# A cross-attention kernel: when the next context is loaded, and where a step's side work stands

## The chip, the cores and the metric

The kernel runs on one core of a Trainium2 chip. The metric is the device time of one execution in microseconds. The core's engines work from queues of their own and meet through semaphores: TensorE (PE in the profile) multiplies, VectorE (DVE), ScalarE (ACT) and GpSimd (POOL) work on elements, SyncE (SP) issues transfers.

## The reference

Eight batches of 100 query rows of 128 numbers attend to 1444 context rows of 128 numbers, in 16 heads of width 64:

```
qh = x @ W_qs;  kh = ctx @ W_ks;  vh = ctx @ W_vs          (16 heads of 64)
attn = softmax(qh . kh / 8)                                per head, over 1444 context rows
out  = (attn . vh) @ fc_w + fc_b + x
y    = layernorm(out) * ln_g + ln_b
```

## The kernel before

The head's matrices are merged once: A = W_q W_k' per head, so that a query set (`q`) meets the raw context, and M = W_v fc_w, so that the raw context is averaged and projected behind it. The 16 heads times 100 rows of a batch are 1600 rows, cut in 13 tiles of 128. A batch is 13 steps, one a tile; the tiles form four groups (0 to 2, 3 to 5, 6 to 8, 9 to 12). Operands are split in a high and a low half, so that a product is three matmuls.

In step t TensorE computes, chunk by chunk (3 chunks of up to 512 context rows), the scores of tile t+1 (L524 to L526) and the transposes of the weights of tile t (L648, L650); then the step's side jobs; then some slots of the context product of the group before (L714 to L718). The third chunk's transposes wait for VectorE's low half of the first, since there are two transpose banks. VectorE takes the row maxima (L865, and L869 for the tile), and the low halves of the transposed weights (`wt_lo`, L990); ScalarE copies their high halves (`wt_hi`, L835), then takes the exponentials of the next tile (L753, L758), then works on the side jobs' results.

The side jobs (`SIDES`) are: transposes of the next batch's context in steps 5, 7 and 9 (`ctxT`, L532); the output projection of the batch before in step 4 (`proj`, L725); and in batches 0 to 3 the query sets of later batches (`Q`, L551 to L553): 16 for batches 1 to 3 in batch 0 (up to two a step from step 3), 16 for batches 4 to 7 in batches 1 to 3 (the last of them in their first steps: 1, 2, 3, 6, 8, 10; 0, 1, 2, 3, 6, 8; 0 to 3). `X` in step 0 of batch 1 (and at the end of step 2 of batch 0) transposes the rows of x for them. ScalarE writes a set's high half to a stage slot (L774) behind the exponentials of the same step, VectorE its low half (L875) in the middle of the next step, SyncE stores both to device memory (L399) and later loads a batch's queries from there (L412). There are three slots for the first sets and two for the second; ScalarE waits until the slot's last store has landed.

SyncE works through its own list in order, and a wait holds all behind it. In a batch before the last it first waits until GpSimd has split the running context (`ctx_lo_done`) and loads the next one over it (L364, L367). Then, step by step, it spreads a group's reciprocals in the group's last step (L386, L391, with a round trip through memory), stores queries (L399), and in steps 2, 5, 8 and 11 loads queries. GpSimd splits a chunk of a batch's context when the last product of the batch before has read the old halves, which is in steps 0 to 2.

Scores and side jobs share a ring of five banks, taken in turn; a job waits until what stood in its bank has been read out (`wait_for_bank`). In the first three steps of batch 0 (`LATE_STEPS`) banks are given by a list of their own.

Of the kernel before, what the change touches and what calls it, by code (L numbers as in the profile page):

```python
# [33 lines left out]
CHUNKS = 3  # L34
CS = SLOTS // CHUNKS
QG = 4
RING = 5
# [15 lines left out]
LOOP, LAST = 4, 5  # L53
# [11 lines left out]
def cross_attention(nc, x, ctx, w_q, w_k, w_v, fc_w, fc_b, ln_g, ln_b, out):  # L65
# [4 lines left out]
    TILES = -(-ROWS // P)  # L70
# [24 lines left out]
    def group_of(t):  # L95
        return next(g for g in range(NG) if t in GROUPS[g])
# [17 lines left out]
    def last_tile_of(n):  # L114
        return (QB * n + QB - 1) // P

    def set_of(n):
        return n // HEADS, n % HEADS
# [4 lines left out]
    def sides(kind, t):  # L123
        return SIDES[kind].get(t, [])

    def step_entries(kind, t):
        scores = [("s", t + 1, c) for c in range(CHUNKS)] if (kind, t) != (LAST, TILES - 1) else []
        return scores + [(what, t, n) for what, n in sides(kind, t)]


    bank_of = [{} for _ in range(LAST + 1)]
    for kind in range(1, LAST + 1):
        entries = [e for t in range(TILES) for e in step_entries(kind, t)]
        if kind == LAST:
            entries += [("s", TILES, c) for c in range(CHUNKS)]
        for i, e in enumerate(entries):
            bank_of[kind][e] = (i - len(entries)) % RING


    LAST_PROJ, LAST_PRODUCT = ("s", TILES, 0), ("s", TILES, 1)  # L140


# [11 lines left out]
    plain = [e for e in early + list(LATE.values()) if e[0] not in ("s", "q", "ctxT", "X")]  # L154


    first_bank = bank_of[0]
    first_bank.update(early_bank)
    for t in range(LATE_STEPS):
        for c in range(CHUNKS):  # L160
            n = CHUNKS * t + c
            first_bank["s", t + 1, c] = (0, 4, PV_BANK, 3)[n % 4]
            first_bank["t", t, c] = (T0_BANK, T1_BANK)[n % TBANKS]
            first_bank[LATE[t, c]] = (1, 2)[n % 2]
        assert not sides(0, t)
    entries = [e for t in range(LATE_STEPS, TILES) for e in step_entries(0, t)]
    for i, e in enumerate(entries):
        first_bank[e] = (i - len(entries)) % RING
    in_order = [list(banks) for banks in bank_of]


# [6 lines left out]
    def filled(e):  # L178
        return plain.index(e) + 1

    with ExitStack() as stack:
# [3 lines left out]
        def sem(name):  # L185
            return stack.enter_context(nc.semaphore(name))
# [92 lines left out]
        ctxT_ready, ctxT_hi_done, ctxT_lo_done = sem("ctxT_ready"), sem("ctxT_hi_done"), sem("ctxT_lo_done")  # L279
        ctx_hi_done, ctx_lo_done = sem("ctx_hi_done"), sem("ctx_lo_done")  # L280
# [82 lines left out]
        def load_ctx(sp, b):  # L363
            sp.dma_start(ctx_in[:, 0:FULL, :],  # L364
                         ctx[b, 0:P * FULL, :].rearrange("(p s) d -> p s d", s=FULL)).then_inc(ctx_loaded, 16)
            for copy in range(3):
                sp.dma_start(ctx_in[REST * copy:REST * copy + REST, FULL, :], ctx[b, P * FULL:K, :])\  # L367
                  .then_inc(ctx_loaded, 16)

        @block.sync  # L370
        def _(sp):
            sp.dma_start(w_in[:, 0:WHALF], w_q[:, 0:WHALF]).then_inc(wq_loaded[0], 16)
            sp.dma_start(x_in[:, :, :], x.rearrange("b q d -> q b d")).then_inc(x_loaded, 16)
            sp.dma_start(w_in[:, WHALF:], w_q[:, WHALF:]).then_inc(wq_loaded[1], 16)
            sp.dma_start(fc_in[:, :, :], fc_w.rearrange("(n p) d -> p n d", p=P)).then_inc(fc_loaded, 16)
            for n, row in enumerate((fc_b, ln_g, ln_b)):
                sp.dma_start(rows_in[:, n, :], row.rearrange("(a d) -> a d", a=1).broadcast_to([Q, P]))\
                  .then_inc(rows_loaded, 16)
            sp.wait_ge(start_filled, filled(("wqT", 1)))
            sp.dma_start(w_in[:, :], w_v).then_inc(wv_loaded, 16)  # L380

            def spread_reciprocals(b, g, first):

                n = len(GROUPS[g])
                sp.wait_ge(recip_ready, b * NG + g + 1)
                sp.dma_start(recip_line[g, 0:P * n].rearrange("(p t) -> p t", t=n),  # L386
                             recip[:, GROUPS[g].start:GROUPS[g].stop]).then_inc(recip_stored, 16)
                sp.wait_ge(recip_stored, b * 16 * NG + 16 * (g + 1))
                if not (first and g == 0):
                    sp.wait_ge(attended_done, b * NG + g)  # L390
                sp.dma_start(recip_rows[:, 0:P * n], recip_line[g:g + 1, 0:P * n].broadcast_to([P, P * n]))\  # L391
                  .then_inc(rows_spread, 16)

            def store_queries(n):

                i, h = set_of(n)
                sp.wait_ge(q_lo_done, QBLOCKS + n + 1)
                for store, part in zip((q_store_hi, q_store_lo), stage_of(n)):
                    sp.dma_start(store[SETS[i].start - 1:SETS[i].stop - 1, :, Q * h:Q * h + Q].rearrange("b p q -> p b q"),  # L399
                                 part.rearrange("p (b q) -> p b q", q=Q).bitcast(F32))\  # L400
                      .then_inc(q_stored[i][h % STAGES[i]], 16)

            def load_queries(b, n, kind):


                if kind in (1, LOOP):
                    for stored in stored_to(0 if kind == 1 else 1, QG * n + QG - 1):
                        sp.wait_ge(*stored)
                sp.wait_ge(scores_ready, (b - 1) * NC + CHUNKS * (last_tile_of(n) + 1))
                part = slice(QB * n, QB * n + QB)  # L410
                for store, q in ((q_store_hi, q_hi), (q_store_lo, q_lo)):
                    sp.dma_start(q[:, part].bitcast(F32), store[bass.ds(b - 1, 1), :, part].rearrange("b p q -> p (b q)"))\  # L412
                      .then_inc(q_loaded[n], 16)


            LOADS = {2: 0, 5: 1, 8: 2, 11: 3}
            FIRST_LOADS = {7: 0, 9: 1, 11: 2}

            def body(b, kind):
                if kind != LAST:  # L420
                    sp.wait_ge(ctx_lo_done, b * CHUNKS + CHUNKS)
                    sp.wait_ge(ctxT_ready, b * CHUNKS + CHUNKS)
                    load_ctx(sp, b + 1)
                for t in range(TILES):
                    if t == GROUPS[group_of(t)].stop - 1:
                        spread_reciprocals(b, group_of(t), kind == 0)
                    for what, n in sides(kind, t):
                        if what == "Q":
                            store_queries(n)
                    if (kind, t) == (1, 0):  # L430
                        load_queries(b, QBLOCKS - 1, 1)
                    if kind != LAST and t in (FIRST_LOADS if kind == 0 else LOADS):
                        load_queries(b + 1, (FIRST_LOADS if kind == 0 else LOADS)[t],
                                     1 if kind == 0 else LOOP if kind in (3, LOOP) else kind + 1)
            batches(sp, body)

            sp.wait_ge(result_ready, B - 1)
            sp.dma_start(out[0:B - 1].rearrange("b q d -> q b d"), z[:, 0:B - 1, :]).then_inc(stored, 16)
            sp.wait_ge(result_ready, B)
            sp.dma_start(out[B - 1], z[:, B - 1, :]).then_inc(stored, 16)  # L440
            sp.wait_ge(stored, 32)
# [71 lines left out]
        def _(pe):  # L513
# [104 lines left out]
            def body(b, kind):  # L618
# [70 lines left out]
                for t in range(TILES):  # L689
                    ahead = not (last and t == TILES - 1)  # L690
                    for c in range(CHUNKS):
                        if ahead:
                            next_scores(t, c)
                        elif c != 1:
                            if c == 0:
                                wait_for_bank(LAST_PROJ, b, kind)
                                pe.wait_ge(attended_done, b * NG + 2)
                            project_out(bank(LAST_PROJ, kind), *((0, 3) if c == 0 else (3, ready_heads(2))))
                        transpose_weights(t, c)
                        if first and t < LATE_STEPS:  # L700
                            start(LATE[t, c])
                        if not ahead:
                            context_product(t, c)
                    for what, n in sides(kind, t):
                        side(t, what, n)
                    if ahead:
                        context_product(t)

            def product(g, s, pv=pv):

# [359 lines left out]
```

## Time and profile before

| | |
|---|---|
| time, median of 3 runs | 696.11 us (694.26 to 696.66) |
| profiled execution | 696.35 us, span 694.6 us |
| busy: TensorE, its weight loads | 639.1, 567.9 us |
| busy: VectorE, ScalarE, GpSimd | 486.4, 438.4, 74.0 us |
| mean granted TensorE clock | 0.969 of full |
| DMA | 39.66 MB, 57 GB/s over the span |

Busy times overlap. TensorE's matmuls are pipelined, so its busy time says that it was not idle, not that it ran at its peak; the granted clock of a stretch says at which of its two levels (1.2 and 2.4 GHz) it ran: 1.00 is the upper all the time, 0.50 the lower. A wait is put down to the operation that ended it.

### The profile page before, as it was taken

The page shows a single profiled execution, that of the slowest core. Times are in us where ns is not written, and L with a number is a line of the kernel's source. Part 1 is how long each engine was busy: PE and PEld are TensorE (multiplying, and loading weights), DVE is VectorE, ACT ScalarE, POOL GpSimd, SP SyncE. Part 2 cuts the span into 40 slices and gives each one's busy share as a digit, 9 for nine tenths or more (in the row PEclk, how much of TensorE's full clock was granted, in tenths as well). Part 3 has the DMA queues.
Part 4 walks back from the last instruction along what each step waited for, and adds up shares of the span by engine and source line. Part 5 has one row for each costly group of instructions (what it writes and reads, how often), then busy time and mean ns, then how long its engine had stood idle before and what let it go on. Part 6 is the DMA issues. An engine that isn't in the chain of part 4 may idle for free.

```text
span 694.6 us, 11689 instructions
## 1 busy us (share of the span) xinstructions
PE 639.1 (92%) x3860; PEld 567.9 (82%) x3860; DVE 486.4 (70%) x1057; ACT 438.4 (63%) x1129; POOL 74.0 (11%) x93
## 2 busy tenths in 40 slices
PE   7988887988999499994999999999999999999997
PEld 6867766778988498884988898888988898889896
DVE  2765666655887458874588778777778768876884
ACT  2656556545776357763477666776677767775782
POOL 5310000130002100012000120013000400021000
PEclk8989999998999799998899999999999999999999
DMA  5202243333231332303312021111111021200101
GB/s 168 76 13 63 73 89 78 92 94 83 60 82 41 93 82 60 83 17 93 83 36 57 20 81 36 37 39 45 41 39 49 14 80 35 59 16 12 13 12 40
DMA packets 53043, 39.66 MB, mean 57 GB/s; under 512 B 36284, under 2 KB 50312, under 8 KB 53000
## 3 DMA queue, kind: packets, MB, share of 16 engines
q1 hardware_dynamic: 52424, 37.80, 21.7%
q10 hardware_dynamic: 576, 1.30, 0.6%
q8 instruction: 25, 0.41, 0.3%
q14 instruction: 18, 0.15, 0.1%
HBM read 27.15 MB, written 11.93 MB: 56 GB/s over the span
## 4 chain that ended last, share of the span: by engine, by line
PE 77%; DVE 10%; ACT 3%; DMA 3%; issue 3%; POOL 1%; SPq 1%; DVEq 0%; ACTq 0%; POOLq 0%
PE tbank L648 15%; PE pv L714 9%; PE pv L716 8%; PE pv L715 8%; PE ring L524 8%; PE ring L525 7%; PE ring L526 7%; PE ring L725 4%; DVE wt_lo L990 4%; DVE mx L865 4%; DMA q_store_lo<-stage 2%; ACT wt_hi L835 2%; PE ring L532 2%; PE tbank L650 1%; DMA x_in<-in_x_dram 1%
## 5 line engine op out<-in xcount | busy, mean ns | idle before, releaser
L835 ACT ACTIVATE wt_hi<-tbank 128x512 fp32r<-128x512 f32 (+1 forms) x312 | 181.4, 582 | 197.0 <-PE tbank L648 139.2
L865 DVE TENSOR_REDUCE mx<-ring 128x1 f32<-128x512 f32 (+1 forms) x309 | 193.7, 652 | 109.0 <-PE ring L526 108.6
L990 DVE TENSOR_TENSOR wt_lo<-tbank,wt_hi 128x512 fp32r<-128x512 f32 (+3 forms) x312 | 189.3, 620 | 58.7 <-ACT wt_hi L835 58.7
L648 PE MATMUL tbank<-ident,weights 128*128 128x128 f32 (+1 forms) x1144 | 179.0, 274 | 27.5 <-DVE wt_lo L990 27.0
L753 ACT ACTIVATE weights<-ring,neg_max 128x512 f32<-128x512 f32 (+1 forms) x309 | 200.4, 660 | 0.3
L648 PEld LDWEIGHTS tbank<-ident,weights 128*128 128x128 f32 (+1 forms) x1144 | 137.9, 141 | 75.7 <-issue 40.0
L524 PE MATMUL ring<-ctxT_hi,q_hi 128*128 128x512 f32 (+2 forms) x309 | 136.5, 442 | 3.4 <-DVE xT_lo L881 3.4
L714 PE MATMUL pv<-wt_hi,ctx_hi 128*128 128x384 f32 (+1 forms) x341 | 125.0, 367 | 0.0
L525 PE MATMUL ring<-ctxT_lo,q_hi 128*128 128x512 f32 (+2 forms) x309 | 118.7, 384 | 0.0
L526 PE MATMUL ring<-ctxT_hi,q_lo 128*128 128x512 f32 (+2 forms) x309 | 118.2, 383 | 0.0
L715 PE MATMUL pv<-wt_hi,ctx_lo 128*128 128x384 f32 (+1 forms) x341 | 117.7, 345 | 0.0
L716 PE MATMUL pv<-wt_lo,ctx_hi 128*128 128x384 f32 (+1 forms) x341 | 117.7, 345 | 0.0
L483 POOL TENSOR_TENSOR ctx_hi<-ctx_in,one 128x512 fp32r<-128x512 f32 (+1 forms) x24 | 23.2, 969 | 539.9 <-PE pv L716 511.4
L714 PEld LDWEIGHTS pv<-wt_hi,ctx_hi 128*128 128x128 f32 x341 | 65.0, 191 | 1.7
L526 PEld LDWEIGHTS ring<-ctxT_hi,q_lo 128*128 128x128 f32 x309 | 58.4, 189 | 9.5
L715 PEld LDWEIGHTS pv<-wt_hi,ctx_lo 128*128 128x128 f32 x341 | 65.1, 191 | 0.8
L716 PEld LDWEIGHTS pv<-wt_lo,ctx_hi 128*128 128x128 f32 x341 | 64.7, 190 | 1.2
L524 PEld LDWEIGHTS ring<-ctxT_hi,q_hi 128*128 128x128 f32 x309 | 58.9, 191 | 5.6 <-DVE xT_lo L881 3.6
L753 ACT ACTIVATION_READ_ACCUMULATOR weights<-ring,neg_max 128x1 f32 x309 | 62.6, 203 | 0.0
L525 PEld LDWEIGHTS ring<-ctxT_lo,q_hi 128*128 128x128 f32 x309 | 59.4, 192 | 0.4
L758 ACT ACTIVATE weights<-ring,neg_max 128x72 f32<-128x72 f32 x103 | 33.8, 328 | 0.0
L774 ACT ACTIVATE stage<-ring 128x300 fp32r<-128x300 f32 (+1 forms) x32 | 14.8, 478 | 30.1 <-DMA q_store_lo<-stage 30.1
(121 smaller groups left out, 492.4 us busy)
## 6 DMA issues: line engine op xcount, KB each, us to landing
q_hi<-q_store_hi SPq DMA_DIRECT2D x28, 200.0 KB, 3.7
q_lo<-q_store_lo SPq DMA_DIRECT2D x28, 200.0 KB, 3.9
ctx_in<-in_ctx_dram SPq DMA_DIRECT2D x7, 704.0 KB
recip_rows<-recip_line SPq DMA_DIRECT2D x24, 192.0 KB, 4.1
q_store_hi<-stage SPq DMA_DIRECT2D x16, 200.0 KB, 3.7
q_store_lo<-stage SPq DMA_DIRECT2D x16, 200.0 KB, 4.3
q_store_hi<-stage SPq DMA_DIRECT2D x16, 150.0 KB, 2.8
q_store_lo<-stage SPq DMA_DIRECT2D x16, 150.0 KB, 3.1
```

What stands on the lines that cost most here:

```text
L524: pe.matmul(o, q_hi[:, lhs], ctxT_hi[:, parity, keys], start=True, stop=False)
L525: pe.matmul(o, q_hi[:, lhs], ctxT_lo[:, parity, keys], start=False, stop=False)
L526: pe.matmul(o, q_lo[:, lhs], ctxT_hi[:, parity, keys], start=False, stop=True).then_inc(scores_ready, 1)
L648: done = pe.transpose(dst[:, i, 0:r], weights[0:r, t % 2, keys_of(s)], ident[0:r, 0:r])
L714: pe.matmul(pv[:, 0:w], ctx_hi[:, s, :], hi, start=(s == 0), stop=False)
L715: pe.matmul(pv[:, 0:w], ctx_lo[:, s, :], hi, start=False, stop=False)
L716: done = pe.matmul(pv[:, 0:w], ctx_hi[:, s, :], lo, start=False, stop=False)
L753: done = act.activation(weights[:, t % 2, START[c]:START[c] + WIDTH[c]], src[:, 0:WIDTH[c]], ACT.Exp, bias=neg_max[:, t:t + 1], accum_out= ...
L758: done = act.activation(weights[:, t % 2, K:K + 2 * REST].rearrange("p (a k) -> p a k", a=2), again.broadcast_to([P, 2, REST]), ACT.Exp, b ...
L835: act.activation(wt_hi[g % 2][:, CS * c:CS * c + CS, at:at + r], tbank[k % TBANKS][:, :, 0:r], ACT.Copy).then_inc(wt_hi_done, 1)
L865: dve.tensor_reduce(mx[:, t, c:c + 1], src[:, 0:WIDTH[c]], AX.X, ALU.max).then_inc(chunk_max, 1)
L990: done = dve.tensor_tensor(wt_lo[g % 2][:, part, at:at + r], tbank[k % TBANKS][:, 0:n, 0:r], wt_hi[g % 2][:, part, at:at + r].bitcast(F32) ...
```

## The change

Three edits. SyncE's wait and load of the next context move from the head of a batch to step 3, ahead of that step's own work. TensorE's side jobs of a step come behind the step's context product. The order in which banks of the ring are taken changes (`TURN`) and is counted on from batch 0.

```diff
-    bank_of = [{} for _ in range(LAST + 1)]
-    for kind in range(1, LAST + 1):
-        entries = [e for t in range(TILES) for e in step_entries(kind, t)]
-        if kind == LAST:
-            entries += [("s", TILES, c) for c in range(CHUNKS)]
-        for i, e in enumerate(entries):
-            bank_of[kind][e] = (i - len(entries)) % RING
...
+    bank_of = [{} for _ in range(LAST + 1)]
     first_bank = bank_of[0]
...
+    TURN = [4, 2, 3, 0, 1]
     entries = [e for t in range(LATE_STEPS, TILES) for e in step_entries(0, t)]
+    ends = len(entries)
     for i, e in enumerate(entries):
-        first_bank[e] = (i - len(entries)) % RING
+        first_bank[e] = TURN[i % RING]
+    for kind in range(1, LAST + 1):
+        entries = [e for t in range(TILES) for e in step_entries(kind, t)]
+        if kind == LAST:
+            entries += [("s", TILES, c) for c in range(CHUNKS)]
+        for i, e in enumerate(entries):
+            bank_of[kind][e] = TURN[(ends + i - len(entries)) % RING]
...
+            CTX_STEP = 3
 
             def body(b, kind):
-                if kind != LAST:
-                    sp.wait_ge(ctx_lo_done, b * CHUNKS + CHUNKS)
-                    sp.wait_ge(ctxT_ready, b * CHUNKS + CHUNKS)
-                    load_ctx(sp, b + 1)
                 for t in range(TILES):
+                    if t == CTX_STEP and kind != LAST:
+                        sp.wait_ge(ctx_lo_done, b * CHUNKS + CHUNKS)
+                        sp.wait_ge(ctxT_ready, b * CHUNKS + CHUNKS)
+                        load_ctx(sp, b + 1)
                     if t == GROUPS[group_of(t)].stop - 1:
...
+                    if ahead:
+                        context_product(t)
                     for what, n in sides(kind, t):
                         side(t, what, n)
-                    if ahead:
-                        context_product(t)
```

## Rows read from the trace of the kernel before

**Rows 1.** Waits of all engines: waiting engine, line, releaser: us, times, longest.

```profile
ACT stage L774 <- DMA q_store_lo<-stage: 30.1, 5, 10.1
PE tbank L648 <- DVE wt_lo L990: 27.0, 12, 9.3
...
PE ring L551 <- DVE ctxT_lo L893: 5.1, 3, 1.8
...
PE ring L532 <- DVE stage L875: 4.6, 3, 1.5
...
PE ring L551 <- DVE stage L875: 4.2, 3, 1.5
...
PE ring L524 <- DVE xT_lo L881: 3.4, 1, 3.4
...
PE ring L551 <- DVE xT_lo L881: 1.7, 1, 1.7
```

**Rows 2.** Waits of SyncE's queue, same columns.

```profile
SPq L364 <- POOL ctx_lo L488: 109.2, 6, 20.0
```

**Rows 3.** Timeline of batch 2's step 3: start, length, instruction, idle before it.

```profile
232.58 0.33 SPq L364 DMA_DIRECT2D ctx_in<-in_ctx_dram  x1
...
234.66 0.51 SPq L399 DMA_DIRECT2D q_store_lo<-stage  x1
...
239.35 0.50 ACT L774 ACTIVATE stage<-ring 128x400 fp32r<-128x400 f32 x1 [9.83 <-DMA q_store_lo<-stage]
...
241.21 0.87 PE L648 MATMUL tbank<-ident,weights 128*128 128x128 f32 x3 [9.04 <-DVE wt_lo L990]
```

**Rows 4.** Windows: stretch, length, busy by engine, clock, DMA share, GB/s.

```profile
227.10:242.20 15.10, 6.06 (x34) 5.21 (x33) 5.73 (x14) 3.90 (x11) 3.00 (x5) 0.76 0.40 107
242.20:250.50 8.30, 8.30 (x45) 7.81 (x45) 4.47 (x9) 4.59 (x12) 0.00 (x0) 0.81 0.45 122
401.90:407.20 5.30, 5.30 (x33) 4.69 (x32) 5.16 (x12) 3.92 (x11) 3.01 (x5) 1.00 0.00 0
407.20:413.10 5.90, 5.90 (x40) 5.42 (x39) 4.01 (x9) 3.96 (x11) 0.00 (x0) 1.00 0.42 135
413.10:421.50 8.40, 8.40 (x64) 7.92 (x63) 4.02 (x9) 3.96 (x11) 0.00 (x0) 1.00 0.31 73
...
147.20:159.80 12.60, 6.63 (x38) 5.94 (x38) 4.46 (x9) 3.95 (x11) 1.93 (x1) 0.87 0.54 152
159.80:170.40 10.60, 10.60 (x68) 10.12 (x68) 4.49 (x10) 4.26 (x11) 0.00 (x0) 0.83 0.41 107
...
220.80:227.10 6.30, 6.30 (x38) 5.63 (x37) 4.50 (x10) 4.36 (x12) 2.33 (x2) 1.00 0.00 0
41.30:51.10 9.80, 6.43 (x23) 5.48 (x24) 4.89 (x12) 4.02 (x12) 0.00 (x0) 0.65 0.15 23
...
57.80:65.30 7.50, 5.94 (x36) 5.21 (x36) 4.79 (x11) 4.68 (x13) 0.00 (x0) 1.00 0.31 82
...
396.20:401.90 5.70, 5.70 (x35) 5.04 (x34) 3.97 (x9) 3.92 (x11) 2.33 (x2) 1.00 0.01 1
```

**Rows 5.** Timeline of batch 0, steps 3 and 5.

```profile
44.15 0.47 DVE L881 TENSOR_TENSOR xT_lo<-ring,xT_hi 128x300 fp32r<-128x300 f32 x1 [1.36 <-ACT xT_hi L778]
...
44.67 0.80 PE L524 MATMUL ring<-ctxT_hi,q_hi 128*128 128x512 f32 x1 [3.38 <-DVE xT_lo L881]
...
62.16 0.42 ACT L774 ACTIVATE stage<-ring 128x300 fp32r<-128x300 f32 x1 [1.28 <-DMA q_store_lo<-stage]
...
64.66 0.49 PE L648 MATMUL tbank<-ident,weights 128*128 128x128 f32 x3
```

**Rows 6.** Instruction groups by shape: count, busy us, mean ns, idle before.

```profile
L865 DVE TENSOR_REDUCE mx<-ring 128x1 f32<-128x512 f32 x206 | 141.1, 685 | 104.3 <-PE ring L526 103.9
```

**Rows 7.** Window and timeline of batch 4's context load and its first reader.

```profile
411.00:413.00 2.00, 2.00 (x17) 1.79 (x16) 1.74 (x3) 1.04 (x3) 0.00 (x0) 1.00 0.00 0
...
420.96 0.60 PE L532 MATMUL ring<-ident,ctx_in 128*128 128x128 f32 x4
```

## The prediction, on record before the result

> **What bounds the kernel now.** I read the waits by engine first, then the SyncE queue's own, then windows cut at the instruction that ends a step's row maxima, and last the timeline at two places.
>
> The table of waits shows TensorE standing still in three ways [rows 1]. It waits 27.0 us in 12 places for the low half of the weights; three of them, one each in batches 1, 2 and 3, make up 24.3 us (the longest 9.3). It waits 13.9 us (5.1, 4.6 and 4.2) in nine places of batch 0, each about 1.5 us, and 1.7 us in batch 1, all at the start of a side job, for a bank or operand that VectorE still has to finish. And it waits 3.4 us once, before a score product, for VectorE's `xT_lo`. ScalarE's 30.1 us for the store of the queries belong to the first kind.
>
> How the first kind comes about is read in the timeline of batch 2 [rows 3]. SyncE issues the next context at 232.58 us, directly behind it the store of a query set, the low half at 234.66. ScalarE, which has stood 9.83 us for that stage slot, gets it at 239.35, and TensorE, whose third transposes need the low half of a chunk behind ScalarE's copy, starts again at 241.21 after 9.04 us. What held SyncE is its own wait for GpSimd's last `ctx_lo` of the running batch: 109.2 us in 6 batches, up to 20 at once [rows 2]. Set at the head of a batch, that wait can end only after step 2, when the last product of the previous context frees the buffer; the stores of steps 0 to 2 stand behind it though their data were ready.
>
> The windows show the second price: after such a stop TensorE runs at the lower of its two clock levels for a while. Batch 2's two steps at the stop have a granted clock of 0.76 and 0.81, while the same steps of batch 4 have 1.00 and TensorE busy in 5.30 of 5.30 and 5.90 of 5.90 us [rows 4]. So the steady batches are bound by TensorE itself, and batches 0 to 3 by waits.
>
> **The change, part by part.**
>
> *Load moved to step 3.* SyncE issues the same four loads and the same waits, behind the reciprocals of group 0, up to three query stores and one query load. With that the store of step 0 is issued as soon as its low half exists, in step 1, and is needed by ScalarE at the end of step 2. A store took 4.7 us from its issue to ScalarE's start even with the context in front of it [rows 3]; the time from the low half to the next use of the slot is more than a step (6.3 us [rows 4]). So the stall goes whole, not in part. I price it with the same steps of batch 4, which have no query work, plus 0.6 us for the query job (6.3 against 5.7 us, the step before in batches 2 and 4). Batch 2: 15.1 - 5.3 - 0.6 = 9.2, and 8.3 - 5.9 - 0.6 = 1.8: 11.0 us. Batch 1: 12.6 - 5.9 - 0.6 = 6.1, and 10.6 - 8.4 = 2.2: 8.3 us. Batch 3 repeats batch 2 with a stop longer by 0.2: 11.2 us [rows 1, 4]. Together 30.5 us. What is late next: nothing in these steps, since TensorE then has the steady batches' work plus a query.
>
> The load itself now comes later in SyncE's queue. In batch 4 its transfers were over by 411.0 (DMA share 0.00 in the next two microseconds), while the first transposes that read it start at 420.96 [rows 7]: 10 us of cover. In front of it now stand a query load and the store of step 2, each 400 KB (128 rows of 400 floats, two halves); at the 4.7 us that such a store took, they cost 9.4 us if nothing overlapped, and the side job's new place gives some 2 us back. In batch 0 the load leaves behind the reciprocals of step 2, which follow `xT_lo` (44.6 us [rows 5]), and has two steps and a half until step 5's side job. Bounds: 0 and 2 us in each of four batches; I take 0.
>
> *Side work behind the products.* No work is added; a step issues the same matmuls in another order. The ten side jobs that waited now come behind 2 to 5 slots of products, some 1 to 2.6 us of TensorE work, against stalls of 1.5: 13.9 + 1.7 = 15.6 us go. Part comes back, because the step gets shorter and other chains show. Two of ScalarE's five waits for stores are in batch 0 (slots used again one step later). In the first, ScalarE starts the second query at 62.16 [rows 5]; its copy (0.42), the next high half (0.60) and the low half (0.7, as the maximum of equal width [rows 6]) end at 63.9, while the third transposes, which need it, start at 64.66 now and would be ready at 64.66 - 1.5 = 63.15. So 0.8 us stays, and the same again at the second place, in step 11. In step 11 the products are only two slots, 1.0 us, against 1.5 of wait: 0.4. At the turn to batch 1, VectorE takes the last query's low half before that batch's first maximum: 0.5, an estimate. Sum 2.5, so 13.1 us net. Bounds: 15.6 (nothing comes back) and 6 (a second us in each shortened step).
>
> In batches 4 to 7 the order changes too (context transposes in steps 5, 7 and 9, output projection in step 4). TensorE has no idle time there to win [rows 4]. ScalarE meets a context block about when its exponentials end. Bounds: a gain of 0.5 us a batch, a loss of 0.5 us in each of three steps of four batches, 6 us; I take 0, since the copies that follow have TensorE's next score product before them.
>
> *Ring of banks.* Before, the position of a batch's entry is its index less the batch's length, modulo 5; after, the same number shifted by batch 0's 49 entries and renamed by TURN. Batch to batch that is a renaming, and no wait changes. Only the join at step 3 of batch 0 changes: the first scores there used bank 1, the `xT` block's, and now use bank 4, free since step 1. The 3.4 us of idle go. The step took 9.8 us at a clock of 0.65 [rows 4]. What is late next is VectorE: `xT_lo` ends at 44.6 [rows 5] whatever the bank, and behind it come a maximum, a low half and two maxima, 2.7 us at 0.685 each [rows 6] and a reciprocal, so that the step ends about 47.3 to 47.6 instead of 51.05. Bounds: 1.7 us (half the idle, clock as now) and 6 us (idle and half clock gone, VectorE no limit); I take 4.0.
>
> *Sum.* 30.5 + 13.1 + 4.0 = 47.6 us. The profiled execution took 696.35 us (the median of the runs is 696.11), so 648.75; I forecast 648.7. Own range 643 to 654.
>
> *A rule against the third part.* The window 57.8 to 65.3 holds transposes, score products and a 1.5 us stop, and keeps a clock of 1.00; 41.3 to 51.1, with a 3.4 us stop, has 0.65 [rows 4]. The Trainium skill, page "TensorE: Matmul & The Clock Gate", section "Part 4: PE-mode transpose", says that transposes do not count as TensorE activity in the way matmuls do. By it, step 3, whose work after the change is scores and transposes between two short waits, could still lose the clock, which is rival C.
>
> **Rivals.**
>
> A. *Batch 0 falls under another chain.* Exponentials, two query copies, high half, low half and maxima of a step form a loop over ScalarE and VectorE that is nearly as long as TensorE's work. For it: 0.8 us late already in the one place worked out [rows 5]. Against: VectorE was busy 4.79 and ScalarE 4.68 of 7.5 us [rows 4]. If each of ten steps gives 1 us back instead of 2.5 in all: 648.7 + 7.5 = 656.2.
>
> B. *SyncE is still held.* The reciprocals of group 0 come before the store of step 2 and wait for their own round trip; were a store late in each of batches 1 to 3, half of the 30.5 us would stay: 664. Against: the stores that ScalarE waited for are those of steps 0 and 1, which now stand in front of it.
>
> C. *The clock falls in step 3 of batch 0 all the same.* The step's 9.8 us less its 3.4 of idle are 6.4 us of work, nearly all at the lower level; at the upper it would be about half, so 3 us are lost again: 652. Against: the stops of 1.5 us that left the clock alone.
>
> D. *Slower.* The load becomes the late one: TensorE reaches the first context block before the context lands, in seven batches. It decides when the loss passes 47.6/7 = 6.8 us a batch, so the load would have to land at 411 + 10 + 2 + 6.8, 19 us later than now [rows 7]. If it landed 20 us later than now, TensorE would lose 8 us a batch: 648.7 + 56 = 704.7. Against: it moves only behind transfers that took 4.7 us each.
>
> E. *It doesn't do what it says*: the ring "turning on through batches" is a renaming and brings nothing there; if the join also brings nothing, 652.7.
>
> **How the numbers follow.** Forecast 0.62, A 0.15, B 0.07, C 0.06, E 0.04, D 0.02; 0.02 for no change and 0.02 for more than forecast. The range 641 to 660 holds the forecast, A, C and E and leaves B, D and most of the rest out. A change under 0.3% (2 us) can't be told from none here: faster 0.96, same 0.02, slower 0.02.
>
> **What would show it.** Right: ScalarE's wait for the stores falls to about 3 us, all in batch 0; TensorE's three long waits are gone; steps 3 to 5 of batches 1 to 3 are within 0.6 us of batch 4's, at a clock of 1.00; the side jobs' waits vanish from TensorE's list; step 3 of batch 0 ends near 47.5 us; batches 4 to 6 keep their length. Wrong: a wait of TensorE for `ctx_in`, SyncE's wait for `ctx_lo` still tens of us in batches 1 to 3 ahead of a store, batch 0's steps above 6.8 us, or batches 4 to 6 longer by a microsecond each.

## The result, and the profile after

The changed kernel took 647.39 us (median of 4 runs, 647.14 to 647.52) beside 696.38 us for the kernel before on the same chip: ratio 0.930, 95% interval 0.928 to 0.932. The forecast was 648.7 us. The profiled execution's span fell from 694.6 to 645.8 us.

First the waits, in the columns of [rows 1] and [rows 2]; these are of the changed kernel, all engines and then SyncE's queue (code lines are one higher than before, SyncE's excepted):

```profile
PE tbank L649 <- DVE wt_lo L991: 5.7, 14, 1.5
...
ACT stage L775 <- DMA q_store_lo<-stage: 3.1, 2, 1.6
```

```profile
SPq L386 <- DVE recip L1026: 300.6, 29, 26.8
SPq L399 <- DVE stage L876: 102.9, 24, 9.6
```

The three long stops of TensorE are gone: 27.0 us with a longest of 9.3 became 5.7 with a longest of 1.5. ScalarE waits for stores twice, in batch 0. The row of side jobs that waited for VectorE is gone but for 0.5 us, and so is SyncE's wait for `ctx_lo`: when the list comes to it in step 3, it has already been met. SyncE still waits 534 us in all (582 before), but for reciprocals and for the low halves of query sets, each in its turn.

The timeline of batch 2 after the change answers to [rows 3]:

```profile
196.24 0.51 SPq L399 DMA_DIRECT2D q_store_lo<-stage  x1
...
202.49 0.51 SPq L399 DMA_DIRECT2D q_store_lo<-stage  x1
203.13 0.52 ACT L775 ACTIVATE stage<-ring 128x400 fp32r<-128x400 f32 x1
...
209.61 0.50 ACT L775 ACTIVATE stage<-ring 128x400 fp32r<-128x400 f32 x1 [0.40 <-PE ring L554]
...
210.12 0.43 SPq L364 DMA_DIRECT2D ctx_in<-in_ctx_dram  x1
...
222.83 0.60 PE L533 MATMUL ring<-ident,ctx_in 128*128 128x128 f32 x4
```

The stores of steps 0 and 1 leave at 196.2 and 202.5 us; ScalarE fills the slots again in steps 2 and 3, at 203.1 and 209.6. At the first it doesn't wait, and at the second it waits 0.40 us for TensorE's query job, no longer for the slot. The context leaves SyncE at 210.1.

The windows of the changed kernel that answer to [rows 4]: step 3 of batch 0, the two steps of batch 1 and of batch 2 that held the stops (of batch 2 the later one first), and the whole of batch 4. Its last line is batch 4 of the kernel before, for comparison.

```profile
41.75:47.69 5.94, 4.10 (x25) 3.11 (x24) 4.50 (x11) 4.14 (x12) 0.00 (x0) 1.00 0.02 2
...
129.30:135.70 6.40, 6.40 (x40) 5.92 (x40) 4.46 (x10) 4.45 (x12) 1.36 (x1) 1.00 0.83 158
135.70:144.10 8.40, 8.40 (x65) 7.91 (x64) 4.52 (x10) 3.99 (x11) 0.00 (x0) 1.00 0.45 143
206.70:213.20 6.50, 6.50 (x41) 6.01 (x40) 4.48 (x9) 4.51 (x12) 0.00 (x0) 1.00 0.58 137
200.80:206.70 5.90, 5.90 (x36) 5.25 (x35) 5.76 (x13) 4.28 (x12) 3.02 (x5) 1.00 0.30 70
```

```profile
336.30:410.40 74.10, 73.62 (x454) 65.32 (x453) 57.61 (x125) 52.20 (x136) 7.66 (x9) 1.00 0.20 46
...
385.00:459.00 74.00, 73.43 (x454) 65.32 (x453) 57.48 (x126) 52.13 (x135) 7.67 (x9) 1.00 0.17 46
```

In the steps of batches 1 and 2 TensorE is busy throughout at a clock of 1.00, where before it had 0.76 to 0.87. Cut at the end of each tile's maxima, batches 0 to 3 shrank by 15.6, 11.1, 11.1 and 11.5 us (99.16 to 83.56, 89.22 to 78.09, 87.99 to 76.94, 87.93 to 76.42) and batches 4 to 6 by nothing (74.1 to 74.2 before and after).

### The profile page after: what moved, and what is told of

Read it like the earlier page. It is cut to its first block, busy times and chain, and to the rows that moved or that the text cites. A ratio compares the mean times of both kernels' runs of the same rounds, so it can differ in the third digit from the quotient of the medians.

```text
span 645.8 us, 11689 instructions
## 1 busy us (share of the span) xinstructions
PE 629.0 (97%) x3860; PEld 557.6 (86%) x3860; DVE 486.0 (75%) x1057; ACT 439.4 (68%) x1129; POOL 74.0 (11%) x93
## 4 chain that ended last, share of the span: by engine, by line
PE 81%; DVE 10%; ACT 3%; issue 3%; DMA 2%; DVEq 0%; SPq 0%; ACTq 0%
PE tbank L649 16%; PE ring L525 9%; PE pv L715 9%; PE pv L717 8%; PE pv L716 8%; PE ring L526 8%; PE ring L527 8%; PE ring L726 4%; DVE wt_lo L991 3%; DVE mx L866 3%; ACT wt_hi L836 2%; PE ring L533 1%; PE tbank L651 1%; ACT weights L754 1%; DMA x_in<-in_x_dram 1%
## 5 line engine op out<-in xcount | busy, mean ns | idle before, releaser
L649 PEld LDWEIGHTS tbank<-ident,weights 128*128 128x128 f32 (+1 forms) x1144 | 136.1, 140 | 54.9 <-issue 18.6
L649 PE MATMUL tbank<-ident,weights 128*128 128x128 f32 (+1 forms) x1144 | 176.8, 271 | 6.4 <-DVE wt_lo L991 5.7
L525 PE MATMUL ring<-ctxT_hi,q_hi 128*128 128x512 f32 (+2 forms) x309 | 137.9, 446 | 0.0
L995 DVE TENSOR_TENSOR wt_hi<-tbank,wt_hi 36x128 fp32r<-36x128 f32 (+1 forms) x104 | 30.1, 289 | 1.4
```

What stands on the lines that cost most here:

```text
L525: pe.matmul(o, q_hi[:, lhs], ctxT_hi[:, parity, keys], start=True, stop=False)
L649: done = pe.transpose(dst[:, i, 0:r], weights[0:r, t % 2, keys_of(s)], ident[0:r, 0:r])
```

## The experiments

The runs change one part each; ratios are against the kernel before on the same chip.

**The load alone**

```diff
             def body(b, kind):
-                if kind != LAST:
-                    sp.wait_ge(ctx_lo_done, b * CHUNKS + CHUNKS)
-                    sp.wait_ge(ctxT_ready, b * CHUNKS + CHUNKS)
-                    load_ctx(sp, b + 1)
                 for t in range(TILES):
+                    if t == CTX_STEP and kind != LAST:
+                        sp.wait_ge(ctx_lo_done, b * CHUNKS + CHUNKS)
+                        sp.wait_ge(ctxT_ready, b * CHUNKS + CHUNKS)
+                        load_ctx(sp, b + 1)
```

> The kernel before with the load of the next context moved to step 3, nothing else. My theory: all of the stop in batches 1 to 3 comes from SyncE's wait for ctx_lo standing in front of the query stores. In the traces before and after, the steps at the stop shrank by 8.4 us in batch 1 (12.64 to 6.42 and 10.55 to 8.36), 11.1 in batch 2 and 11.5 in batch 3: 31 us. So 665 to 666 us, ScalarE's wait for stores down to about 3 us, batch 0 as before with its 1.5 us side stops. Rival (the side order did part of it, because the stop also needs the side job early): 670 or more, with a wait of some us left in step 3 of these batches.

Measured: 665.54 us, ratio 0.9561 (0.9547 to 0.9574). Batches 1 to 3 shrank by 8.4, 11.0 and 11.5 us; ScalarE's wait for stores is 3.4 us, all in batch 0, whose side jobs wait as before. Wait of this kernel:

```profile
ACT stage L776 <- DMA q_store_lo<-stage: 3.4, 2, 1.9
```

The rival falls: the side order isn't needed for it.

**The side order alone**

```diff
+                    if ahead:
+                        context_product(t)
                     for what, n in sides(kind, t):
                         side(t, what, n)
-                    if ahead:
-                        context_product(t)
```

> The kernel before with the side jobs behind the products, nothing else. My theory: it removes only the ten stops at side jobs in batch 0 and at step 1 of batch 1. Between the traces before and after, these stretches shrank by 11.8 us (batch 0 from the tile 4 maximum on), 0.9 (turn to batch 1) and 2.0 (step 1 of batch 1): 14.6 us, so about 682. The three stops of 6 to 9 us for query stores stay. Rival (the new order also helps the steady batches or the stops for stores): below 679. Rival (the old ring makes the jobs wait in the next score product instead): above 688.

Measured: 681.08 us, ratio 0.9782 (0.9765 to 0.9798), 15.2 us less. The long stops are still there, one in each of batches 1 to 3, and the stop for `xT_lo` as well. Waits of this kernel, all engines, and SyncE's:

```profile
ACT stage L774 <- DMA q_store_lo<-stage: 27.7, 5, 9.8
PE tbank L648 <- DVE wt_lo L990: 25.7, 14, 9.0
...
PE ring L524 <- DVE xT_lo L881: 3.4, 1, 3.4
```

```profile
SPq L364 <- POOL ctx_lo L488: 106.8, 6, 19.5
```

Six steps of batch 0 that had taken 7.6 to 8.2 us take 5.9 to 6.3. The stops for stores got shorter by 1.6, 0.8 and 0.3 us (4.38, 8.25 and 8.99 for 5.97, 9.04 and 9.26), which I had not allowed for; the steps around them got shorter by 1.5 us in all, nearly all of it in batch 1. So the first rival is right about the stops, in a small part of the 15.2 us. The steady batches keep 74.1 us, and no job waits in a score product instead, so the rest of it and the second rival fall.

**The ring alone**

```diff
-        first_bank[e] = (i - len(entries)) % RING
+        first_bank[e] = TURN[i % RING]
...
-            bank_of[kind][e] = (i - len(entries)) % RING
+            bank_of[kind][e] = TURN[(ends + i - len(entries)) % RING]
```

> The kernel before with the new order of banks alone. My theory: batch to batch it is a renaming, and it acts only at the join in step 3 of batch 0, which shrank by 3.8 us between the traces (9.77 to 5.95): 692.5 us, all of it in that step, and granted clock 1.00 there. Rival (the join's gain needs the products in front of the side jobs): 694 to 696. Rival (the ring matters in every batch): below 690, with shorter steps in batches 4 to 6.

Measured: 693.39 us, ratio 0.9962 (0.9944 to 0.998): faster by 1.4 to 3.9 us. In its trace the step takes 5.95 us and the clock stays up; window of this kernel, without the last 0.5 us of the step:

```profile
41.00:46.50 5.50, 3.66 (x23) 2.68 (x23) 4.09 (x11) 3.75 (x11) 0.00 (x0) 1.00 0.02 2
```

All other batches are within 0.4 us of what they were, so the third rival falls: between batches the new order is a renaming. The second rival (694 to 696) is not excluded by the timed runs, whose interval ends at 694.9, but by the trace, where the step is short without the products in front. The median gain is smaller than 3.8 us; the section on the prediction says what varies in that step. The three parts alone add up to 30.8 + 15.2 + 2.9 = 48.9 us, and all together gave 49.0. That this fits so well is in part chance, since 1.5 of the 15.2 us are a part of the stops that the load's move takes away anyhow.

**More stage slots on the kernel before**

```diff
-STAGES = [3, 2]
+STAGES = [6, 4]
...
+        A_place = nc.sbuf_base
         A = sb("A", [P, HEADS, P])
...
+        more = nc.alloc_sbuf_tensor_at("stage_more", [P, 2 * HEADS * KD], F32R, offset=A_place)
...
-            return [stage[:, (2 * slot + half) * w:(2 * slot + half + 1) * w] for half in range(2)]
+            half_way = STAGES[i] // 2
+            where = stage if slot < half_way else more
+            slot %= half_way
+            return [where[:, (2 * slot + half) * w:(2 * slot + half + 1) * w] for half in range(2)]
...
+                if i == 0 and h == STAGES[0] // 2:
+                    act.wait_ge(A_lo_done, 4)
```

> The kernel before, load and side jobs where they were, with six stage slots for the first query sets and four for the second instead of three and two (the added ones lie over A, which is no longer read then; ScalarE waits once for its last reader). My theory: the load at the batch's head costs only through the stage slots; with four, the set of step 3 in batches 1 to 3 uses a slot stored a batch ago, so ScalarE doesn't wait though SyncE is still held for 18 us: 665 to 667 us, SyncE's wait for ctx_lo unchanged at about 109 us less what the shorter batches take off. Rival (what costs is the load itself beside the stores, or late query loads behind it): a stop stays in batches 1 to 3, and the time stays above 680.

Measured: 665.64 us, ratio 0.9559 (0.9545 to 0.9573), the same as the load alone, though SyncE is held as long as ever. SyncE's waits, and the two windows of batch 2 where the stop was:

```profile
SPq L369 <- POOL ctx_lo L493: 108.9, 6, 19.6
```

```profile
217.50:223.40 5.90, 5.90 (x36) 5.22 (x35) 5.75 (x14) 4.30 (x11) 3.01 (x5) 1.00 0.02 3
223.40:229.90 6.50, 6.50 (x42) 6.01 (x41) 4.50 (x10) 4.38 (x12) 0.00 (x0) 1.00 0.94 241
```

So 109 us of waiting in SyncE's queue cost nothing by themselves. They cost 31 us through one thing, a slot that ScalarE could not fill again. The DMA share is 0.94 in the second window, and TensorE is busy throughout.

**The load issued by GpSimd**

```diff
             def body(b, kind):
-                if kind != LAST:
-                    sp.wait_ge(ctx_lo_done, b * CHUNKS + CHUNKS)
-                    sp.wait_ge(ctxT_ready, b * CHUNKS + CHUNKS)
-                    load_ctx(sp, b + 1)
...
+                if not last:
+                    pool.wait_ge(ctx_lo_done, b * CHUNKS + CHUNKS)
+                    pool.wait_ge(ctxT_ready, b * CHUNKS + CHUNKS)
+                    load_ctx(pool, b + 1, ctx_next)
```

> The kernel before with the load of the next context issued by GpSimd, right behind its last ctx_lo of a batch, with a semaphore of its own; SyncE issues no context any more and waits for none. The load starts at the same moment as before, so it runs beside the same query stores. My theory (SyncE's wait in front of the stores is the cost): the stops in batches 1 to 3 go, 665 to 667 us, like the load moved alone. Rival (the context's transfer in front of the stores delays them): ScalarE still waits 3 us or more in each of batches 1 to 3, 672 or more. If issuing from GpSimd has a price of its own, it shows in batches 4 to 6 as well, which were 74.1 us.

Measured: 665.62 us, ratio 0.956 (0.954 to 0.958). The load starts when the buffer is free, as before, and the stops are gone. The load issued in batch 2, in this kernel's timeline, and ScalarE's wait for stores, all of it in batch 0:

```profile
224.42 0.59 POOL L365 DMA_DIRECT2D ctx_in<-in_ctx_dram  x1 [0.30 <-POOL ctx_lo L488]
```

```profile
ACT stage L778 <- DMA q_store_lo<-stage: 3.2, 2, 1.8
```

So it was the place of wait and load in SyncE's list. What the transfer alone would cost a store behind it this run doesn't show, since the stores of steps 0 and 1 now leave at 214.06 and 220.32 us, ahead of the load. Batch 4 takes 74.1 us, so issuing from GpSimd has no price that shows.

**Side jobs first again in batches 4 to 7**

```diff
-                    if ahead:
+                    if ahead and kind < LOOP:
                         context_product(t)
                     for what, n in sides(kind, t):
                         side(t, what, n)
+                    if ahead and kind >= LOOP:
+                        context_product(t)
```

> The changed kernel with side jobs ahead of the products again in batches 4 to 7, where no queries are made. My theory: there TensorE has no idle time and the order is worth nothing: 647.4 us within 0.5, batches 4 to 6 at 74.1 to 74.2 us. Rival (the new order hides or costs something for context blocks and the projection): off by 1 to 4 us, 0.2 to 1 us a batch.

Measured: 647.36 us, ratio 0.930 (0.929 to 0.932); batches 4 to 6 at 74.1 us. The order is worth nothing where TensorE hardly waits (it is busy 73.6 of the 74.1 us).

**The load in step 5**

```diff
-            CTX_STEP = 3
+            CTX_STEP = 5
```

> The changed kernel with the load two steps later in SyncE's list, in step 5. Prices rival D of the forecast, the load becoming the late one. My theory: the list position costs only where stores stand in front of the load late: in batch 0 the load then follows the store of step 4's second query, whose low half is made in step 5, so it leaves at about 64 us, lands about 4 us later, and TensorE, there at 63, waits some 5 us and then runs slow for a while: 7 us in all. In batches 1 to 3 one store more stands in front, made a step earlier: no wait; in batches 4 to 6 nothing stands between. 654 to 656 us. Rival (the cover is thin everywhere, as D has it): TensorE waits for the context in most batches, 665 or more.

Measured: 657.27 us, ratio 0.944 (0.942 to 0.946), 9.9 us above the change. The timeline of its batch 0 shows the wait, the only one of its kind in the run:

```profile
64.24 0.52 SPq L399 DMA_DIRECT2D q_store_lo<-stage  x1
64.88 0.46 SPq L364 DMA_DIRECT2D ctx_in<-in_ctx_dram  x1
...
70.38 1.08 PE L533 MATMUL ring<-ident,ctx_in 128*128 128x128 f32 x4 [7.43 <-DMA ctx_in<-in_ctx_dram]
```

The mechanism is as expected, and 1.3 us above the upper end of what I gave: the context landed 5.5 us after its issue, behind two stores, and the step took 15.5 us for 5.9. Batches 1 to 6 are as in the change. So the forecast's rival D is a real mechanism; here it decides in one batch only.

**More stage slots on the changed kernel**

```diff
-STAGES = [3, 2]
+STAGES = [6, 4]
...
+        more = nc.alloc_sbuf_tensor_at("stage_more", [P, 2 * HEADS * KD], F32R, offset=A_place)
...
+            where = stage if slot < half_way else more
```

> The changed kernel with six stage slots for the first query sets and four for the second (the added ones over A). In the changed kernel ScalarE waits twice for a store in batch 0, 3.1 us, and TensorE stands 0.9 us behind the first; my forecast priced both together at 1.6 us. Theory: ScalarE's waits for stores are gone, steps 4 and 12 of batch 0 get about 0.8 and 0.4 us shorter, nothing else moves: 646.0 to 646.8 us. Rival (another chain is as long there): 647.4, no change, with TensorE's wait put down to another instruction.

Measured: 645.32 us, ratio 0.927 (0.926 to 0.929) beside 647.36 of the run above on the same chip: 2.0 us less, more than I gave. (Cut at the maxima, what a step's side job delays shows in the interval behind it.) Step 5's interval in batch 0 went from 6.98 to 5.90 and the last from 6.67 to 6.20; the rest is from the start, which varies. This is the fastest version that was run.

**Even products on top of that**

```diff
-PRODUCT_SLOTS = [4, 4, 4, 5, 3, 4, 4, 4, 4, 3, 3, 2, 4]
+PRODUCT_SLOTS = [4, 4, 4, 5, 3, 4, 4, 4, 4, 3, 3, 3, 3]
```

> The changed kernel with more stage slots (as in the run before) and the last four steps' context products of 3, 3, 3 and 3 slots instead of 3, 3, 2 and 4. Theory: in batch 0 TensorE's last wait at a side job, 0.45 us in step 11, is there because only two slots of products stand in front of it; with three it goes, and no other stop changes. In the steady batches TensorE has no idle time, so moving a slot from step 12 to step 11 changes nothing: 644.5 to 645.3 us. Rival (the short last tile's step, 4.6 us for 4.3 us of TensorE work by the neighbouring steps, is bound by ScalarE and VectorE, and a slot moved into it is free): 0.2 to 0.3 us a batch, 642.5 to 644.

Measured: 647.51 us, ratio 0.930 (0.928 to 0.932): by the median 2.2 us slower than the run it builds on, which ran on another chip; the two intervals just touch. Neither theory foresaw that. The wait at step 11's side job did go, but TensorE stops 0.73 us, for a low half of the weights, at the turn to batch 1, and batch 0 takes the 82.0 us that it took before. Batches 4 to 6 take 0.3 to 0.7 us longer: the last interval of a batch grew from 4.6 to 5.1 us as a slot was added, and the next batch's first shrank by as much only at the turn to batch 2, otherwise by less or not at all. Windows of this kernel, around the turn to batch 6, show TensorE idle behind the shorter last product:

```profile
478.40:483.60 5.20, 5.20 (x31) 3.98 (x30) 3.97 (x10) 3.43 (x11) 0.00 (x0) 1.00 0.28 79
483.60:488.90 5.30, 5.01 (x31) 4.18 (x30) 4.40 (x11) 3.85 (x11) 0.00 (x0) 1.00 0.13 15
```

The fourth slot covered something at the turn. The waits name 0.5 us of it, once, at the first scores of batch 3, which wait for ScalarE's exponentials; the rest is not settled.

## Why the prediction was right, point by point

Between the two traces the three parts gave 31.0, 14.6 and 3.8 us, for 30.5, 13.1 and 4.0 forecast; less a start that is 0.5 us later, that is the 48.8 us between the spans. The forecast names two ranges, 643 to 654 and 641 to 660, and 647.39 lies in both.

**The stop at the stores: right, 30.5 us forecast, 31.0 measured** (8.4, 11.1 and 11.5 by steps between the two traces; 30.8 alone). Three runs that take the wait away in three ways (the load later in SyncE's list, more slots, another issuing engine) end within 0.1 us of each other. Pricing by the same step of a batch without the stop took in the slow clock behind it without needing to know how long that lasts.

**Side work behind the products: right, and a little low, 13.1 us forecast, 14.6 between the traces and 15.2 alone.** What came back was foreseen in kind. The waits of TensorE in batch 0's later steps of the changed kernel:

```profile
PE tbank L649 <- DVE wt_lo L991: 1.4, 3, 0.9
PE ring L552 <- DVE stage L876: 0.5, 1, 0.5
```

The 0.9 is the place behind the first of ScalarE's two store waits, priced at 0.8; the 0.5 is the bank in step 11, priced at 0.4. The second store wait and the turn to batch 1 cost less than the 0.8 and 0.5 that I gave them: with more slots, which take both store waits away, the two intervals are 1.1 and 0.5 us shorter, 1.6 together, as forecast, and the stop at the turn is 0.36. By these two rows 1.9 us of stops came back, for 2.5 forecast. Besides, 0.4 of the 14.6 is in step 4, which the ring alone shortens as much, and 1.5 of the 15.2 is in the stops of batches 1 to 3. Rival A, batch 0 under a loop of ScalarE and VectorE, did not come: its steps from step 3 on are 5.9 to 7.0 us, and the longest, 6.99, is the one with the 0.9 us stop. That one is above the 6.8 us that I had named as a sign of being wrong, but its cause is the store wait that I had priced, not a loop.

**The ring: right in place and size, but the idle did not go, 4.0 us forecast, 3.8 between the traces, 1.4 to 3.9 alone.** In the changed kernel TensorE no longer stops 3.4 us, but twice for less; timeline of step 3:

```profile
42.87 0.66 PE L649 MATMUL tbank<-ident,weights 128*128 128x128 f32 x4 [0.38 <-ACT weights L754]
...
44.63 0.47 DVE L882 TENSOR_TENSOR xT_lo<-ring,xT_hi 128x300 fp32r<-128x300 f32 x1 [1.36 <-ACT xT_hi L779]
...
46.71 0.52 PE L649 MATMUL tbank<-ident,weights 128*128 128x128 f32 x3 [1.46 <-DVE wt_lo L991]
```

VectorE is late next, as the forecast had it, and the step ends at 47.7 us (47.3 to 47.6 forecast, in a trace whose `xT_lo` ends 0.5 us earlier). That the 3.4 us of idle go was wrong: 1.84 us of idle stay, so only 1.5 went. The other 2.3 us are TensorE's work, busy for 4.10 us where it had been busy for 6.43 at a clock of 0.65. The end by VectorE, from which the gain was worked out, came out all the same; it gives 3.5 to 3.8 us, and the 4.0 that I took had no working of its own.

What the forecast took as fixed and is not: what the old 3.4 us stop cost. The stop is the same in five traces with the old ring, but the step around it took 9.77, 8.55, 8.68, 9.71 and 9.58 us. One of them, the load alone, beside the 0.65 of [rows 4]:

```profile
41.70:50.20 8.50, 5.12 (x24) 4.46 (x25) 4.76 (x11) 4.20 (x12) 0.00 (x0) 0.80 0.11 5
```

In each of the five TensorE started again at 0.50 after the stop, and the clock came back at another moment, some 3 us later with the load alone and over 5 us later in the kernel before. So by these traces the gain is 2.6 to 3.8 us, within the interval of the ring alone. That isn't all that varies: the six timed runs of the ring alone, which have no such stop, spread from 691.43 to 696.16 us, and why is open.

**The clock in that step: rival C did not come.** The window 41.75:47.69 above keeps 1.00 with TensorE busy for 4.10 of 5.94 us and about half of its matmuls transposes. The Trainium skill ("TensorE: Matmul & The Clock Gate", "Part 4: PE-mode transpose") says that transposes do not count as TensorE activity in the way matmuls do; by that the step could have lost the clock, and nothing here shows the rule at work.

**The load's cover: right, but thinner than before.** In batch 2 of the changed kernel the transfers are over by 218, and the first reader comes at 222.83; these windows show the DMA share in the last column but one:

```profile
216.00:218.00 2.00, 2.00 (x20) 1.95 (x18) 0.00 (x0) 0.00 (x0) 0.00 (x0) 1.00 0.69 178
218.00:220.00 2.00, 2.00 (x15) 1.68 (x13) 0.96 (x2) 0.60 (x1) 0.00 (x0) 1.00 0.00 0
```

That is 4.8 us of cover. In batch 4, which had 10 before and has no stores, the transfers are over by 366 and the first reader comes at 373.92: 8 us. In batch 2, from the load's issue to the end of the transfers it is 8 us, with the queries and the store of step 2 issued just ahead of it.

## What to carry to other kernels

A wait in an issuing queue costs what stands ready behind it, so look for the first engine that needs something out of that queue, not for the longest wait; here 109 us of waiting cost 31 us, and twice the slots cured it as well as the new place did. Price a stop by the same step without it, slow clock included. Put a side job behind work that needs nothing new; it hides a wait only for as long as that work lasts (in step 11, with two slots of products in front, 0.5 us of wait stayed).

## What was not expected of the hardware

TensorE's stops of about 1.5 us in batch 0 left the clock at 1.00 in the trace of the kernel before, and I argued from that. With the load alone, one of nine such stops was followed by a slower stretch. The stop, and a window that begins in its last 0.7 us:

```profile
97.56 0.55 PE L534 MATMUL ring<-ident,ctx_in 128*128 128x128 f32 x3 [1.55 <-DVE stage L877]
```

```profile
96.90:104.90 8.00, 7.34 (x35) 6.43 (x36) 3.50 (x8) 3.83 (x11) 0.00 (x0) 0.79 0.57 101
```

The clock was 0.79 there, and one interval took 9.28 us for 7.73. So a stop of 1.5 us is not safe from it; it was seen once in five traces with nine such stops each, too few for a price. The forecast's case against rival C, that such stops leave the clock alone, was weaker than I took it to be.
